# Two of four streams summed by load, VectorE add and store; the fourth stream's target rows gathered

### What does this kernel compute?

```python
for _ in range(3):                                   # three message passes
    e = concatenate([h[src], h[dst]], axis=-1)
    e = relu(e @ Wm1 + bm1)
    e = e @ Wm2 + bm2
    m = segment_sum(e, dst, num_segments=n_nodes)
    h = relu(concatenate([h, m], axis=-1) @ Wn + bn)
...
Q, K, V = x @ WQ, x @ WK, x @ WV                     # one attention over the edges, 8 heads
score = K[src] * Q[dst] * (1.0 / sqrt(dh)) * (edge_attr @ WE)
s = exp(clip(sum(score, axis=-1), -5.0, 5.0))
wV = segment_sum(V[src] * s[:, :, None], dst, num_segments=N)
Z = segment_sum(s, dst, num_segments=N)
```

### Which lines change?

Streams 0 and 1 (3 chunks, part 0) are no longer accumulated by DMA: SP loads their rows of the table ("bands"), VectorE adds them to the sums in PSUM, and ScalarE's queue stores the result. Streams 2 and 3 stay with GpSimd. Stream 3's window is no longer loaded; GpSimd gathers its 128 target rows and TensorE transposes them, in place of 3 chunks of picking. In the passes the sums of a group are taken one step later. The bands of group n-3 (passes) or n-4 (attention) are loaded behind the other loads of group n. At setup VectorE also tests that the windows of groups far enough apart don't cross. The core of the diff:

```diff
+LAG = 6
+PARTS = ((0, 1), (3,), (2,))
+PART_AT = (0, 3, 6)
...
+PASS_PLAN = Plan(picked=(0, 1, 2), returned_parts=(0,))
+ATTEND_PLAN = Plan(picked=(0, 1, 2), returned_parts=(0,))
...
-        bases = [pool.value_load(g.bases[0:1, bass.ds(i * 2 * TILES + b * TILES + j, 1)], min_val=0,
-                                 max_val=g.N - WINDOW) for j in range(TILES)]
+        if not plan.accumulated:
+            return
+        bases = {j: load_base(g, pool, i, b, j) for j in plan.accumulated}
         pool.wait_ge(s["result_ready"][b], i + runs + 1)
 
-        wait_for_scatters(s, pool, 1 - b, i + runs + b)
+        wait_for_scatters(s, pool, 1 - b, i + runs + b, plan.accumulated)
         gate(g, pool)
-        for j in range(TILES):
+        for j in plan.accumulated:
...
+def load_bands(g, s, sp, runs, i, b, table, bands, plan):
+
+
+    bases = {j: load_base(g, sp, i, b, j) for j in plan.returned}
+    for j in plan.returned:
+        sp.wait_ge(s["scattered"][1 - b][j], 16 * (i + runs + b))
+        gate(g, sp)
+        sp.dma_start(bands[b][:, chunks_in_sums(j), :].rearrange("p c f -> p (c f)"), window_of(table, bases[j], j)
+                     ).then_inc(s["bands_loaded"][b], 16)
+
+
+def return_bands(g, s, act, runs, i, b, bases, window, plan):
+
+
+    for u in plan.returned_parts:
+        act.wait_ge(s["bands_added"][b], (i + runs) * len(plan.returned_parts) + u + 1)
+        gate(g, act)
+        for j in PARTS[u]:
+            table, rows_in = window(b, j)
+            act.dma_start(window_of(table, bases[j], j), rows_in).then_inc(s["scattered"][b][j], 16)
+
+
+def load_windows(g, s, sp, runs, i, b, table, windows, plan):
 
 
     sp.wait_ge(s["target_rows_picked"][b], i + runs)
     gate(g, sp)
-    for j in PICKED:
-        base = sp.value_load(g.bases[0:1, bass.ds(i * 2 * TILES + b * TILES + j, 1)], min_val=0,
-                             max_val=g.N - WINDOW)
+    for j in plan.picked:
+        base = load_base(g, sp, i, b, j)
...
+                def step(i, b, with_bands):
+                    load_offsets(g, s, sp, runs, i, b, g.near_table, near_offsets, "target_rows_found")
+                    load_windows(g, s, sp, runs, i, b, table, windows, plan)
+                    zero(i, b)
+                    if with_bands:
+                        load_bands(g, s, sp, runs, *ahead(i, b, -3), g.sums[k % 2], bands, plan)
...
+                pe.wait_ge(s["bands_added"][1 - b], (i + runs + b) * len(plan.returned_parts))
+                if plan.accumulated:
+                    pe.wait_ge(s["result_ready"][1 - b], i + runs + b)
+                for u, streams in enumerate(PARTS):
+                    for j in streams:
+                        at = part_of(j)[1]
+                        for c in range(SPANS[j]):
+                            mm = pe.matmul(ps_sum[u][:, (at + c) * D:(at + c + 1) * D],
+                                           spread[b][:, FIRST[j] + c, :], messages[b][:, j, :],
+                                           start=True, stop=True)
+                    mm.then_inc(s["combined"], 1)
...
+                def step(i, b, first, last):
+                    then, earlier = ahead(i, b, 1), ahead(i, b, -1)
                     first_layer(i, b)
                     if not last:
                         turn_sources(*then)
-                        pick_targets(*then, [0, 1])
+                    if not first:
+                        sum_windows(*earlier)
                     second_layer(i, b)
                     if not last:
-                        pick_targets(*then, [2, 3])
-                    sum_windows(i, b)
+                        pick_targets(*then)
...
+                bases = {j: load_base(g, act, i, b, j) for j in plan.returned}
+                if plan.accumulated:
+                    wait_for_scatters(s, act, b, i + runs, plan.accumulated)
+                    for j in plan.accumulated:
+                        u, at = part_of(j)
+                        act.wait_ge(s["combined"], n * len(PARTS) + u + 1)
+                        last = act.copy(window_sums[b][:, chunks_in_sums(j), :].rearrange("p c f -> p (c f)"),
+                                        ps_sum[u][:, at * D:(at + SPANS[j]) * D])
+                    last.then_inc(s["result_ready"][b], 1)
+                return_bands(g, s, act, runs, i, b, bases, window_result_of, plan)
...
+            def add_bands(i, b):
+                n = (i + runs) * 2 + b
+                dve.wait_ge(s["bands_loaded"][b], (i + runs + 1) * 16 * len(plan.returned))
+                for u in plan.returned_parts:
+                    dve.wait_ge(s["combined"], n * len(PARTS) + u + 1)
+                    rows = slice(PART_AT[u], PART_AT[u] + part_chunks(u))
+                    dve.tensor_tensor(window_sums[b][:, rows, :].rearrange("p c f -> p (c f)"),
+                                      ps_sum[u][:, 0:part_chunks(u) * D],
+                                      bands[b][:, rows, :].rearrange("p c f -> p (c f)"),
+                                      ALU.add).then_inc(s["bands_added"][b], 1)
...
+                def step(i, b, first, remain):
                     second_hidden(i, b)
+                    if not first:
+                        add_bands(*ahead(i, b, -1))
                     add_bias(i, b)
                     if remain > 0:
                         dve.wait_ge(s["target_rows_picked"][1 - b], i + b + runs + 1)
                         copy_targets()
-                        find_spread(g, s, dve, runs, i + b, 1 - b, spread,
-                                    lambda: dve.wait_ge(s["combined"], (i + runs) * 2 + b))
+                        spread_targets(*ahead(i, b, 1))
...
+                def step(i, b, with_bands=True, last=False):
+                    load(i, b, True, last)
+                    if with_bands:
+                        load_bands(g, s, sp, 0, *ahead(i, b, -4), g.attn_sums, bands, plan)
...
+                returned = len(plan.returned_parts)
                 pe.wait_ge(s["values_weighted"], n + 1)
                 pe.wait_ge(s["spread_ready"][b], i + 1)
-                for r in range(3):
-                    if r == 0:
-                        pe.wait_ge(s["result_ready"][1 - b], i + b)
-                    if r == 2:
-                        pe.wait_ge(s["part_copied"], 2 * n + 1)
-                    for j in rounds[r]:
+                for u, streams in enumerate(PARTS):
+                    if u == 0:
+                        pe.wait_ge(s["bands_added"][1 - b], (i + b) * returned)
+                        if plan.accumulated:
+                            pe.wait_ge(s["result_ready"][1 - b], i + b)
+                    if u == 2:
+                        pe.wait_ge(s["bands_added"][b], i * returned + 1)
+                    for j in streams:
                         for c in range(SPANS[j]):
-                            at = (place_of(j)[1] + c) * AT
-                            mm = pe.matmul(ps_sum[r % 2][:, at:at + AT], spread[b][:, FIRST[j] + c, :],
+                            at = (part_of(j)[1] + c) * AT
+                            mm = pe.matmul(ps_sum[u % 2][:, at:at + AT], spread[b][:, FIRST[j] + c, :],
                                            messages[b][:, j, :], start=True, stop=True)
...
                         weigh_values(*ahead(i, b, 1))
                     if remain > 1:
                         copy_picked(*ahead(i, b, 2))
+                    add_bands(i, b)
                     if remain > 2:
-                        find_target_rows(g, s, dve, 0, *ahead(i, b, 3), near_offsets, target_row)
-
```

More of the change, by code:

```diff
@@ L25 @@
 from contextlib import ExitStack
+from dataclasses import dataclass
 import concourse.bass as bass
@@ L59, with fetched, gathers, pick_chunks @@
 NOT_KEPT, KEPT, KEPT_LATE = range(3)
+@dataclass(frozen=True)
+class Plan:
+    picked: tuple
+    returned_parts: tuple
+    @property
+    def fetched(self):
+        return tuple(j for j in range(TILES) if j not in self.picked)
+    @property
+    def gathers(self):
+        return TILES + len(self.fetched)
+    @property
+    def pick_chunks(self):
+        return sum(SPANS[j] for j in self.picked)
+    @property
+    def returned(self):
+        return tuple(j for u in self.returned_parts for j in PARTS[u])
+    @property
+    def accumulated(self):
+        return tuple(j for j in range(TILES) if j not in self.returned)
+    @property
+    def band_chunks(self):
+        return sum(SPANS[j] for j in self.returned)
+PASS_PLAN = Plan(picked=(0, 1, 2), returned_parts=(0,))
+ATTEND_PLAN = Plan(picked=(0, 1, 2), returned_parts=(0,))
+def part_of(j):
+    u = [j in streams for streams in PARTS].index(True)
+    return u, sum(SPANS[q] for q in PARTS[u] if q < j)
+def part_chunks(u):
+    return sum(SPANS[j] for j in PARTS[u])
+def chunks_in_sums(j):
+    u, at = part_of(j)
+    return slice(PART_AT[u] + at, PART_AT[u] + at + SPANS[j])
 def rows_of(table, first, n=BLOCK, rows=ROWS):
```

(167 more changed lines are left out.)

138 lines of the change are left out of this document (67 added, 71 removed).

### What did one profiled run look like?

One profiled execution on the slowest core, in us unless ns is written; L12 is line 12 of the kernel. 1 busy time (PEld: TensorE's weight loads), 2 busy tenths in 40 slices (PEclk: granted clock), 3 DMA queues, 4 the chain that ended last, 5 costly groups with the idle time before them and its releaser, 6 DMA issues. The chain is left out here.

```text
span 5301.3 us, 118273 instructions
## 1 busy us (share of the span) xinstructions
PE 4543.1 (86%) x29424; PEld 3660.2 (69%) x29424; DVE 2923.1 (55%) x8277; ACT 1786.1 (34%) x3641; POOL 3233.3 (61%) x3577
## 2 busy tenths in 40 slices
PE   7799999987999999888999999206999999569953
PEld 6677777767777777686777777105888898444433
DVE  3345544533444545434545544576777676765577
ACT  2222222222222222232222222464444444223367
POOL 1488888842888888616888888115888888000034
PEclk9999999999999999999999999657999999889965
DMA  7788888878778778697878888577999999550257
GB/s 264 226 186 186 186 185 187 186 196 281 153 156 156 155 156 155 130 313 176 156 156 155 156 156 156 158 278 183 195 193 193 192 193 183 165 197 0 90 198 277
DMA packets 722928, 962.64 MB, mean 182 GB/s; under 512 B 98375, under 2 KB 602758, under 8 KB 722854
## 3 DMA queue, kind: packets, MB, share of 16 engines
q0 software_dynamic: 315568, 455.80, 44.6%
q1 hardware_dynamic: 403910, 504.85, 31.9%
q10 hardware_dynamic: 3376, 1.12, 0.1%
HBM read 580.16 MB, written 381.22 MB: 181 GB/s over the span
## 5 line engine op out<-in xcount | busy, mean ns | idle before, releaser
L742 POOL DMA_DIRECT2D sums<-window_sums_m x1176 | 1081.7, 1409 | 148.2 <-issue 82.6
L674 POOL DMA_INDIRECT gathered_m<-sums,numbers_m x784 | 785.1, 1001 | 259.4 <-issue 246.1
L1090 ACT COPY window_sums_m<-ps_sum_m 128x512 f32<-128x512 f32 x588 | 315.7, 589 | 1407.4 <-PE ps_sum_m L1031 1397.8
L1017 PE MATMUL ps_turn_m<-target_row_m,windows_m 128*128 128x128 f32 x4704 | 624.4, 276 | 0.0
L973 PE MATMUL ps_msg_m<-Wm2n_sb,hidden_m 128*128 128x128 f32 x4704 | 579.5, 276 | 2.7 <-issue 2.7
L1017 PEld LDWEIGHTS ps_turn_m<-target_row_m,windows_m 128*128 128x128 f32 x4704 | 575.7, 193 | 0.0
L1031 PE MATMUL ps_sum_m<-messages_m,spread_m 128*128 128x128 f32 x4704 | 573.6, 275 | 2.4 <-DVE messages_m L1145 2.4
L1133 DVE TENSOR_SCALAR hidden_m<-ps_hidden_m,bm_col 128x512 f32<-128x512 f32 x294 | 220.9, 751 | 604.1 <-PE ps_hidden_m L963 604.1
L1145 DVE TENSOR_TENSOR messages_m<-ps_msg_m,bm2n_all 128x512 f32<-128x512 f32 x294 | 203.3, 691 | 635.5 <-PE ps_msg_m L973 635.5
L959 PE MATMUL ps_hidden_m<-turned_m,Wm_sb 128*128 128x512 f32 x1176 | 553.3, 593 | 0.0
L963 PE MATMUL ps_hidden_m<-turned_m,Wm_sb 128*128 128x512 f32 x1176 | 552.6, 592 | 0.0
(11 more groups left out here) (181 smaller groups left out, 7242.6 us busy)
## 6 DMA issues: line engine op xcount, KB each, us to landing
sums<-window_sums_m POOLq DMA_DIRECT2D x588, 128.0 KB
sums<-window_sums_m POOLq DMA_DIRECT2D x294, 192.0 KB
sums_in_u<-sums SPq DMA_DIRECT2D x98, 512.0 KB, 4.0
sums<-new_sums_u POOLq DMA_DIRECT2D x98, 512.0 KB, 4.4
windows_m<-sums SPq DMA_DIRECT2D x392, 128.0 KB
near_offsets_m<-near_table SPq DMA_DIRECT2D x294, 128.0 KB
windows_m<-sums SPq DMA_DIRECT2D x196, 192.0 KB
attn_sums<-zeros SPq DMA_DIRECT2D x99, 272.0 KB, 3.0
```

The source lines that it names most:

```text
L674: pool.indirect_dma_start(out=into, out_offset=None, in_=table, in_offset=bass.IndirectOffsetOnAxis(ap=index, axis=0)).then_inc(s["gathere ...
L742: pool.dma_start(window_of(table, bases[j], j), rows_in, accum_op=ALU.add).then_inc(s["scattered"][b][j], 16)
L1017: mm = pe.matmul(to, windows[b][:, FIRST[j] + c, :], target_row[b][:, FIRST[j] + c, :], start=(c == 0), stop=(c == SPANS[j] - 1))
L1090: last = act.copy(window_sums[b][:, 4 * u:4 * u + 4, :].rearrange("p c f -> p (c f)"), ps_sum[u][:, :])
```

### How long did it take before?

| | |
|---|---|
| time, median of 3 runs | 5308.12 us (5308.09 to 5314.36) |
| profiled execution, its span | 5303.13 us, 5301.3 us |
| busy over the span | TensorE 86%, VectorE 55%, ScalarE 34%, GpSimd 61% |
| third pass, 2540 to 2700 us | TensorE 160.00 of 160.00 us busy, DMA 0.81, granted clock 1.00 |
| attention, 3560 to 4520 us | TensorE 832.42 of 960 us busy, DMA 0.91, granted clock 0.96 |

### What did the forecast say?

TensorE was taken to bound the three passes (160.00 of 160.00 us busy) and nearly the attention. 5308 us, less 120 in the passes, plus 815 in the attention, gave 6000 us, range 5740 to 6240.

### Faster or slower?

New time over old: 1.1745, so slower.

The kernel with the change takes 6237.11 us (median of 4 runs, 6231.59 to 6238.63) against 5308.1 us: a ratio of 1.1745, 95% interval 1.1731 to 1.176. The loss is 929 us. The table gives the mean step by stage, worked out from the trace as the time from the first group's second-layer matmul (in the attention: its key and value projection) to the last group's, over 97 steps.

A forecast was written before the change was run, and what follows sets the result against it.

The forecast's parts named there:

- The main cause: Attention: band loads of group n-4 wait behind group n's loads for picks of the step whose sums need the band.
- a forecast 815: Attention: a step of 17 to 18 us against 9, counted as about 8.3 us x 98 = 815 us lost.
- The chain's first half: Attention, picks to added band: SP's loads about 7.5 us, landing up to 3.0 us, band added at 11.6 us.
- The second half: Attention, after the add: last sums 0.5 us, then 6.9 us from projection to turned rows, less 0.9.
- the forecast's own sum: Attention: its terms were put together as a step of 17 to 18 us, about 8.3 us over 9.
- The passes' gain of 120 us: Passes: less picking saves 0.62 us in 294 groups, 182 us at most; 120 counted, band landing 8 to 9 us after picks.
- The strongest way to the other side: Attention: bands land before the first part is summed; 0.62 us saved in all 392 groups, about 5090 us; chance of faster 0.13.
- TensorE's wait for the PSUM: Attention: the sums' third part waits until VectorE has emptied the first part's PSUM, and so for the band; no separate size.

### Why the forecast held, and where its terms were off

**The main cause was named rightly.** In the attention the load of the old rows (the band) for streams 0 and 1 of a group is issued behind the loads of the group four later, and those wait for picks that TensorE makes in the very step that sums the first group. TensorE waits for the added band in the middle of the sums (861.8 us in 98 groups), and the step goes from 8.98 to 18.56 us: 97 steps make 929 us, as much as the whole loss from 5308 to 6237 us. With the load issued one group nearer and every transfer kept, the step was 10.03 us and the kernel 5422.6 us; with no such loads at all they were 8.51 us and 5097.5 us. So for 8.5 of the 9.6 us a step it is neither the added traffic nor VectorE's add nor ScalarE's store, but when the load is issued. The rest is not separated.

**That the time fell inside the range was close, and partly luck.** The forecast was 6000 us and the range ended at 6240; 6237 was measured. The attention cost 929 us for a forecast 815, the passes gained 14 us for a forecast 120, and parts that the forecast left out lost some 18 us: all three err to the same side.

**The chain's first half was sized 1.2 us too long.** The forecast took 7.5 us for SP from its first window to its last band and up to 3.0 us for landing (a figure of a 272 KB store), and had the band added 11.6 us after the picks' end. Measured from the same point, the add was over after 10.4 us (mean of 89 groups of the trace); SP took some 7.1 us and the larger of the two bands a median of 2.1. SP's part is long in part because a load with a base of its own first fetches that base into a register: windows, with a fetch between them, go out 1.17 us apart, and the two bands, whose fetches both come first, 0.60 us apart. The fetches in the attention, in the order count, ns min/median/max, first and last start:

```profile
L799 SPq TENSOR_LOAD <-bases x448: 260/270/289, 3700.9 to 5387.8; - x150
```

The Trainium skill, "DMA: Bandwidth & Descriptors", section "Latency and other measured facts", lists a floor of about 600 ns for a `tensor_load`; the trace does not bear that out, for none of these 448 took longer than 289 ns.

**The second half was sized 2 us too short.** The forecast gave TensorE 6.5 us from the add to the end of the next picks, with no term for a slower clock. It took 8.5 us (mean of the same groups). After 9 us of idling the granted clock was 0.50, and in one step the key and value projection took 3.62 us instead of 1.89. The Trainium skill, "TensorE: Matmul & The Clock Gate", section "What's actually happening", says that the clock follows how busy the engine has recently been; the trace agrees, with 0.50 behind the wait and 0.96 some 5 us later. Over the stage a record of the projection took a mean of 584 ns instead of 385 (8 a step) and one of the sums 328 instead of 289 (16 a step): 1.6 and 0.6 us a step, some 210 us in 97 steps.

**These two errors partly cancel, and most of the attention's miss lies in the forecast's own sum.** The measured parts, 10.4 and 8.5 us, make 18.9; the mean of 18.56 over 97 steps has the first and the last two in it, which take 7 to 10 us. The forecast's terms, 11.6, 0.5 and 6.9 less 0.9, add up to 18.1. It named a step of 17 to 18 us and then counted 8.3 us over 9, which is 17.3. With 18.1 over the measured 8.98 the same terms give about 894 us in 98 groups, 35 under the 929 measured, where 815 is 114 under.

**The passes' gain of 120 us was, for its size, the term most off: it was 14 us.** The smaller picking did save its time, for in the run without the loads every group took 8.67 us instead of 9.25. The forecast had the band land 8 to 9 us after the picks, "about when VectorE wants it", and took that for nearly free. The landing was about right (in one step of the third pass the add started 9.3 us after the picks), but VectorE wanted the band earlier: it had been idle for 5.1 us, and the second layer had been done for 1.8. VectorE works through its instructions in order, so a late band delays the bias and the copy of the target rows behind it. In that step the first layer's second half waited 0.76 us for them, and every second step of the third pass took 9.3 to 9.9 us instead of 8.67. With the band issued ahead of the windows, the second and third pass took 8.67 us in every group and the kernel 124 us less.

**The strongest way to the other side** was that no step would wait and all 392 groups would save 0.62 us, for "about 5090 us". By its own figures that is 243 us, and so 5065. The kernel without the loads took 5097 us, so a gain of about that size is there. The loads keep it from coming: in the second and third pass their place in the order alone, while in the attention the nearer load still left the step at 10.03 us, above the first kernel's 8.98.

**TensorE's wait for the PSUM was described as the link of the chain, and is only one of two.** With the bands' sums in a PSUM that nothing else in the group needs, the step was still 16.39 us: VectorE, held at the add, makes the next group's target rows too late, and the picks wait for them.

### What carries over to other kernels?

When a load is put behind other loads on one queue, find out which wait opens the queue for them and at what point of which step that wait ends: the load can be no earlier, however many groups "late" it is counted. Issue in order of need: a load that is wanted soon goes ahead of loads that only a later step wants. In the passes that order gave back 124 us, and in the attention one step of lead was worth 815 us, both without a byte less moved. A wait that is just long enough to touch an engine working in order is not free either; look at what stands behind it.

### What was not expected of the hardware?

- The clock adds to a long wait. With TensorE idle for about 9 us in every step of about 19, the granted clock of the attention was 0.76, and the matmuls right behind the wait ran at the 1.2 GHz level (634 ns median for one record of the projection against 379 ns before). With the wait shortened to a mean of some 1.6 us, the clock of the stage was 0.93; without loads, 1.00.
- Where the half clock falls depends on where the gap is: with the gap moved ahead of the picks, these took 2.50 us instead of 1.28, and the projection its usual time (385 ns a record).
- A small lateness can show up in every second step only: 8.67 and 9.3 to 9.9 us by turns in the third pass. Why by turns, no run isolates.
